# Regrouping the message stage of a graph kernel: two runs of 32 pairs per tile instead of eight groups of eight

### Which function is being tuned?

```python
# first layer (4 bases, 8 edge types)
Hb = jnp.einsum('ni,bio->bno', h, V)
coef = w_comp[etype]
m = coef[:, 0][:, None] * Hb[0][src]
for b in range(1, nb):
    m = m + coef[:, b][:, None] * Hb[b][src]
m = m * norm[:, None]
agg = jax.ops.segment_sum(m, dst, num_segments=n_nodes)
hn = jax.nn.relu(agg + h @ loop_w + bias)
y = hn @ ffn_w.T + ffn_b + h
...
x = _layernorm(x + layer0(x, ...), axis=-1)
x = _layernorm(x + layer1(x, edge_index, ...), axis=-1)   # two transformer convs with a ReLU between
```

### What was edited?

The eight periods become two phases. In each phase TensorE does 32 pairs in one run, in groups of four pairs ("fours"), each group into a pair of PSUM banks; three pairs of banks are used in turn (six banks; four before), and ScalarE empties them while TensorE goes on. Then come 25 chunks of sums: in the first phase those of the second half of tile u, in four parts with the count transposes between them, then the transposes of the digits and codes of the next tile; in the second phase those of the first half of tile w, in three parts, with the layer's small matmuls between them. The small PSUM results, which had three banks, now share one, so TensorE waits for ScalarE's logarithm of one piece (`read`) before it writes the next piece of counts or the codes. VectorE builds four units ahead instead of two, with as many buffers as before, and its small work moves to other places; the two bias rows 1 and 2 stand together after the last unit of a tile. The first square root on GpSimd moves into the middle of the coefficients.

```diff
-GROUP, PERIODS, BUFS, AHEAD = 8, 8, 4, 2
+GROUP, UNITS, BUFS, AHEAD = 8, 8, 4, 4
+FOURS = 2 * UNITS
...
-PARTS = (0, 6, 12, 18, T)
+PARTS = ((0, 7, 14, 20, T), (0, 9, 18, T))
...
-        psP, psG, psT, psK = ps[0:4], ps[4], ps[5], ps[6]
-        psM = ps[7]
-        psD = psM[:, 128:256].bitcast(BF16).rearrange("p (c n) -> p c n", n=128)
-        psC = psT[:, :].bitcast(BF16).rearrange("p (h n) -> p h n", n=128)
+        psP, psG, psM = ps[0:6], ps[6], ps[7]
+        psD = psM[:, 384:512].bitcast(BF16).rearrange("p (c n) -> p c n", n=128)
+        psC = psM[:, :].bitcast(BF16).rearrange("p (h n) -> p h n", n=128)
+        acc, psY, psX = psM[:, 256:256 + R], psM[0:R, 0:D], psM[:, 128:128 + R]
...
-                if inside(t - 5):
-                    root(t - 5, 1 - par, 0)
+                def first_root():
+                    if inside(t - 5):
+                        root(t - 5, 1 - par, 0)
+
                 if inside(t - 2):
-                    coefs(t - 2, par)
+                    coefs(t - 2, par, first_root)
...
-                    v.wait_ge(pairs_ok, n - (BUFS - 1))
+                    v.wait_ge(pairs_ok, (n - (BUFS - 1)) * 2)
...
-                for k in range(PERIODS):
+                for k in range(UNITS):
                     if k == 0 and inside(z):
+                        first(z, 1 - par)
+                    if k == 2 and inside(z):
                         second(z, 1 - par)
-                    if k == 6 and inside(z):
+                    if k == 4 and inside(z):
                         third(z, 1 - par)
+                    if k == 4 and inside(u):
+                        bias_row(u, 3)
...
-                    if k - 1 in RUN_AT and inside(u):
-                        bias_row(u, RUN_AT[k - 1])
-                    if k == 7 and inside(u):
-                        first(u, par)
-                    if k < PERIODS - AHEAD and inside(w):
+                    if k == UNITS - 1 and inside(t - 1) and (not is_int(t) or t > 2):
+                        slot_kinds(t - 1, 1 - par)
+                    if k < UNITS - AHEAD and inside(w):
                         build_hot(w, 1 - par, k + AHEAD)
-                    if k >= PERIODS - AHEAD and inside(w + 1):
-                        build_hot(w + 1, par, k + AHEAD - PERIODS)
-                    if k == PERIODS - 1 and inside(t - 1):
+                    if k >= UNITS - AHEAD and inside(w + 1):
+                        build_hot(w + 1, par, k + AHEAD - UNITS)
+                    if k == 2 and inside(u):
+                        bias_row(u, 0)
+                    if k == 3 and inside(u):
+                        bias_row(u, 1)
+                        bias_row(u, 2)
...
+            def turn_digits(s, par):
+                pe.wait_ge(kinds_ok, s + 1)
+                for c in range(2):
+                    last = nc.tensor.transpose(psD[:, c, :], digits[par][:, c, :, :].rearrange("p q n -> p (q n)"), eye16[:, :])
+                last.then_inc(digits_ps, 1)
+
             def turn_codes(s, par):
...
                 for b in range(BASES):
-                    nc.tensor.transpose(psK[:, 128 * b:128 * (b + 1)], codes[par][:, b, :, :].rearrange("p q n -> p (q n)"), eye[:, :])
-                if s >= 2 if is_int(s) else True:
-                    pe.wait_ge(h_ok, s - 1)
-                for c in range(2):
-                    last = nc.tensor.transpose(psD[:, c, :], digits[par][:, c, :, :].rearrange("p q n -> p (q n)"), eye16[:, :])
+                    last = nc.tensor.transpose(psM[:, 128 * b:128 * (b + 1)], codes[par][:, b, :, :].rearrange("p q n -> p (q n)"), eye[:, :])
                 last.then_inc(codes_ps, 1)
...
+            def pair_products(w, side):
+
+                for g in range(UNITS * side, UNITS * (side + 1)):
+                    unit, bank = g // 2, g % 3
+                    at = unit % BUFS
+                    if g % 2 == 0:
+                        pe.wait_ge(built, w * UNITS + unit + 1)
+                    if g >= 3:
+                        pe.wait_ge(evac_ok, w * FOURS + g - 2)
+                    elif w >= 1:
+                        pe.wait_ge(evac_ok, (w - 1) * FOURS + (16, 14, 15)[g])
+                    for i in range(4 * g, min(4 * g + 4, PAIRS)):
+                        for q in range(2):
+                            own = slice(SLOTS * q, SLOTS * (q + 1))
+                            last = nc.tensor.matmul(psP[2 * bank + q][0:R, 128 * (i % 4):128 * (i % 4) + COLS], L[own, at, i % GROUP, :],
+                                                    Hw[own, at, i % GROUP, 0:COLS], start=True, stop=True)
+                    last.then_inc(pairs_ok, 1)
...
+            def read(u, i):
+
+                if inside(u):
+                    pe.wait_ge(ln_ok, u * PIECES + i + 1)
+
             def step(t, par):
                 w, u, z = t - 3, t - 4, t - 5
+                if inside(w):
+                    pair_products(w, 0)
+                if inside(z):
+                    pe.wait_ge(y_ok, z + 1)
+                if u == 0:
+                    pe.wait_ge(turned_ok, len(TURNS) + 1)
+                if inside(u):
+                    for i in range(3):
+                        if i > 0:
+                            read(u, i - 1)
+                        turn_counts(u, i)
+                        sums(u, 1, i)
+                    read(u, 2)
+                    turn_counts(u, 3)
+                if inside(w + 1):
+                    turn_digits(w + 1, par)
+                if inside(u):
+                    sums(u, 1, 3)
+                if inside(w + 1):
+                    read(u, 3)
+                    pe.wait_ge(digitsT_ok, w + 2)
+                    turn_codes(w + 1, par)
+
+                if inside(w):
+                    pair_products(w, 1)
+                    sums(w, 0, 0)
+                if inside(w + 1):
+                    pe.wait_ge(codesT_ok, w + 2)
+                if w == 0:
+                    turn_ffn(nc, pe, m, turned_ps, psM)
+                if inside(z):
+                    read(u, 3)
+                    pe.wait_ge(x_ok, z + 1)
+                    nc.tensor.transpose(psX, xnew[1 - par][:, :], eye[0:R, 0:R]).then_inc(x_ps, 1)
+                if inside(u):
+                    read(u, 3)
+                    pe.wait_ge(xt_ok, u + 1)
+                    pe.wait_ge(aggT_ok, u * 2 + 2)
+                    nc.tensor.matmul(acc, loopw[:, :], xt[:, :], start=True, stop=False)
+                    for b in range(BASES):
+                        last = nc.tensor.matmul(acc, V_b[:, b, :], aggT[:, b, :], start=False, stop=(b == BASES - 1))
+                    last.then_inc(m_ps, 1)
+                if inside(w):
+                    sums(w, 0, 1)
+                if inside(u):
+                    pe.wait_ge(h_ok, u + 1)
+                    if inside(z):
+                        pe.wait_ge(x_t_ok, z + 1)
+                    nc.tensor.matmul(psY, hT[:, :], ffnT[:, :], start=True, stop=True).then_inc(y_ps, 1)
+                if inside(w):
+                    sums(w, 0, 2)
             pipeline_loop(pe, step, AFTER, T)
...
-            def evacuate(w, k):
-                n, side = w * PERIODS + k, k // 4
-                act.wait_ge(pairs_ok, n + 1)
-                if k in (0, 4) and (not is_int(w) or w >= 1):
+            def evacuate(w, side):
+                if not is_int(w) or w >= 1:
                     act.wait_ge(agg_ok, w * 2 - 1 + side)
                     act.wait_ge((ctA_ok, ctB_ok)[side], w * PIECES)
-                for bank in range(4):
-                    q, at, c = place(k, bank)
-                    last = nc.scalar.copy(MT[side][:, at:at + 2 * c - 1:2, 0:COLS],
-                                          psP[bank][0:R, :].rearrange("p (i c) -> p i c", c=128)[:, 0:c, 0:COLS])
-                last.then_inc(evac_ok, 1)
+                for g in range(UNITS * side, UNITS * (side + 1)):
+                    act.wait_ge(pairs_ok, w * FOURS + (g + 1))
+                    for q in range(2):
+                        at, c = place(g, q)
+                        last = nc.scalar.copy(MT[side][:, at:at + 2 * c - 1:2, 0:COLS],
+                                              psP[2 * (g % 3) + q][0:R, :].rearrange("p (i c) -> p i c", c=128)[:, 0:c, 0:COLS])
+                    last.then_inc(evac_ok, 1)
 
...
+                if inside(u):
+                    sums_out(u, 0)
+                if inside(w):
+                    evacuate(w, 0)
+                if inside(u):
+                    logs(u, 0)
+                    nc.scalar.copy(xt[:, :], xT[:, bass.ds(u * R, R)]).then_inc(xt_ok, 1)
+                    logs(u, 1)
+                    logs(u, 2)
+                if inside(w + 1):
+                    act.wait_ge(digits_ps, w + 2)
+                    if not is_int(w) or w >= 1:
+                        act.wait_ge(built, w * UNITS)
+                    for q in range(2):
+                        own, pick = slice(SLOTS * q, SLOTS * (q + 1)), slice(q, q + 2 * PAIRS - 1, 2)
```

(168 more changed lines are left out.)

### What does the profiler show before the change?

The page is one execution under the profiler, slowest core; times in us unless marked ns, Lnnn a source line. Parts: engine busy times, 40 slices in busy tenths (PEclk is TensorE's granted clock), DMA queues, the critical chain, the costliest instruction groups (busy, mean ns, idle before and its releaser), DMA issues. The chain is left out here.

```text
span 2085.2 us, 52834 instructions
## 1 busy us (share of the span) xinstructions
PE 2001.2 (96%) x19165; PEld 1649.6 (79%) x19165; DVE 1504.1 (72%) x4141; ACT 1299.2 (62%) x2275; POOL 702.3 (34%) x802
## 2 busy tenths in 40 slices
PE   1899999999999999999997999999999999999998
PEld 1788888888888888888885777777777677777777
DVE  3878788888878887888754666666664677666665
ACT  1476766676666766666662666666665566666665
POOL 3667567756765776567510000000000000000000
PEclk8799999999999999999999999999999999999999
DMA  3011111111111111111112222222211222222220
GB/s 81 6 47 52 53 39 48 53 51 38 48 53 51 38 48 53 51 38 49 46 45 95 97 90 92 92 92 92 84 70 63 82 85 98 99 99 99 99 99 8
DMA packets 43018, 137.00 MB, mean 66 GB/s; under 512 B 9190, under 2 KB 24359, under 8 KB 36484
## 3 DMA queue, kind: packets, MB, share of 16 engines
q1 hardware_dynamic: 38484, 128.24, 17.1%
q0 software_dynamic: 4400, 6.80, 1.4%
HBM read 91.83 MB, written 43.20 MB: 65 GB/s over the span
## 5 line engine op out<-in xcount | busy, mean ns | idle before, releaser
L839 PE MATMUL ps<-matrixT,x_rows 125*128 125x256 f32 (+1 forms) x2500 | 579.9, 383 | 1.7 <-ACT aggT L930 1.7
L1632 DVE CUSTOM_DVE_ANT_0 scores_l<-ps,bias_rows_l 125x500 f32<-125x500 f32 (+1 forms) x700 | 396.6, 619 | 212.0 <-issue 212.0
L911 ACT COPY matrixT<-ps 125x500 f32<-125x500 f32 (+2 forms) x800 | 395.8, 583 | 201.1 <-PE ps L827 197.4
L839 PEld LDWEIGHTS ps<-matrixT,x_rows 125*128 125x128 f32 x2500 | 459.4, 190 | 68.1 <-issue 2.0
L827 PE MATMUL ps<-high_weights,low_onehot 64*125 64x125 f32 x6300 | 404.6, 279 | 12.5 <-ACT matrixT L911 8.8
L1537 ACT COPY weightsT_l<-ps 125x500 f32<-125x500 f32 x400 | 229.7, 575 | 289.0 <-PE ps L1464 288.4
L827 PEld LDWEIGHTS ps<-high_weights,low_onehot 64*125 64x125 f32 x6300 | 366.8, 189 | 47.4 <-issue 29.7
L1464 PEld LDWEIGHTS ps<-eye,scores_l 125*125 125x125 f32 x2500 | 288.1, 189 | 119.1 <-issue 103.7
L1529 ACT ACTIVATE scores_l<-scores_l,neg_max_l 125x1500 f32<-125x1500 f32 x200 | 318.0, 1594 | 20.2 <-DVE neg_max_l L1667 20.2
L1464 PE MATMUL ps<-eye,scores_l 125*125 125x125 f32 x2500 | 325.5, 281 | 5.3 <-ACT weightsT_l L1537 2.7
L1449 PE MATMUL ps<-kT_l,q_tile_l 64*125 64x500 f32 (+1 forms) x1400 | 317.5, 565 | 6.3 <-DVE chunk_max_l L1632 4.4
(11 more groups left out here) (152 smaller groups left out, 1734.5 us busy)
## 6 DMA issues: line engine op xcount, KB each, us to landing
bias_rows_l<-bias SPq DMA_DIRECT2D x50, 1562.5 KB, 6.7
bias<-bias SPq DMA_DIRECT2D x75, 500.0 KB, 2.6
x_rows<-in_x SPq DMA_DIRECT2D x1, 1562.5 KB
bias<-bias SPq DMA_DIRECT2D x25, 62.5 KB
x<-x_rows SPq DMA_DIRECT2D x25, 62.5 KB
x_rows_l<-x SPq DMA_DIRECT2D x25, 62.5 KB
out<-rows_l SPq DMA_DIRECT2D x25, 62.5 KB
dst_int<-in_dst SPq DMA_DIRECT2D x1, 402.8 KB
```

What stands on the lines that cost most here:

```text
L839: last = nc.tensor.matmul(psG[:, BASES * SPLIT * side:BASES * (SPLIT * side + SIDE[side])], x[:, h, :], MT[side][:, 0:SIDE[side], BASES * ...
L911: last = nc.scalar.copy(MT[side][:, at:at + 2 * c - 1:2, 0:COLS], psP[bank][0:R, :].rearrange("p (i c) -> p i c", c=128)[:, 0:c, 0:COLS])
L1632: V.tensor_tensor_reduce(S[par][:, hd, lo:hi], psS[2 * ((par + j) % 2) + hd][0:R, 0:cw[j]], bias[par][0:R, lo:hi], 1.0, FLOOR, ALU.add, AL ...
```

### What were the times without the change?

| | before |
|---|---|
| median of three runs | 2085.98 us |
| profiled execution | 2087.14 us |
| its span | 2085.2 us |
| TensorE matmul busy | 2001.2 us (96%) |
| VectorE busy | 1504.1 us (72%) |
| ScalarE busy | 1299.2 us (62%) |
| GpSimd busy | 702.3 us (34%) |
| line 839, sums (2500 instructions) | 579.9 us busy |
| line 827, pair products (6300 instructions) | 404.6 us busy |

### What happened to the run time?

Run time went down by 1.8%.

The kernel with two phases takes 2049.76 us (2047.83 to 2049.78, four runs) against 2086.1 us beside it: ratio 0.9821, 95% interval 0.9807 to 0.9836. It is 36 us faster, where 2105 us was forecast.

A forecast was written before the change was run, and what follows sets the result against it. TensorE was taken to bound the kernel now, and a new loop through VectorE after the change: 2 + 19 + 1.3 + 20 = 42.3 us a step, about 0.8 us longer, +20 us over 25 steps; 2105 us, range 2060 to 2140.

The forecast's parts named there:

- What bounds the stage: In the message stage TensorE sets the pace, busy for all 41.5 us of a step at full granted clock.
- what is saved: TensorE's switching between runs: eight become two, about 1.1 us saved per step, perhaps 1.5 us; TensorE alone then needs 40.2 us.
- The loop through VectorE: From freed buffers through VectorE's work and the last logarithm to TensorE's second burst: 42.3 us a step, about 0.8 us longer.
- the stretch of VectorE: Four units at about 3 us, two bias rows of about 1.4 us, some 5 us of searches and norms: about 19 us.
- the small work: VectorE's searches and norms, counted beside the units and bias rows in each step: some 5 us.
- The other side: VectorE's instructions nearer their shortest times, 17 us for its stretch, TensorE saturated at 40.2 us: about 2054 us; faster 0.30.

### Why was the prediction wrong?

- **What bounds the stage: right; what is saved: right in its sum, less so in its parts.** The forecast said that TensorE is saturated and that fewer changes between short runs would bring its step to about 40.2 us. It came to 39.86 us, against 41.47 us before, and TensorE still shows no idle time in it. **This is the main cause of the 36 us.** With the long runs of pairs cut into eights again and the sums put between them, and with the banks and buffers of the changed kernel, the step went back to 41.60 us and the kernel to 2093.95 us, no faster than the kernel before (2087.12 us beside it): 1.74 us for 12 more changes of kind, 0.145 us net for each. The forecast took 1.1 us from the pairs and perhaps 0.4 us more from the sums. The pairs gave 0.55 us, as the second long run of a step takes 7.56 us, no less than its pairs took before; the sums gave 0.59 us, and the transposes and small matmuls 0.46 us, for which the forecast had nothing. So it is in part luck that the sum came out near. The shares of the sums and of the small matmuls were read from the timelines and not isolated. The pairs use 64 rows of the array and the sums all of it. The Trainium skill, "TensorEngine Tiling (Array Packing)", section Key Properties, says that changing the tiling mode drains TensorE; that each change has a price here is consistent with it, and no run separates a drain from other costs of a change.
- **The loop through VectorE: the mechanism was right, one term was mis-sized, and that decided the sign.** In the changed kernel VectorE can build the next units only when TensorE has used the first unit of a long run of pairs; the last logarithm of a tile waits for a bias row that VectorE does behind these units, and TensorE's codes and its second run of pairs wait for that logarithm. The forecast added 2 us to the first free unit, 19 us of VectorE's work up to that bias row, 1.3 us to the second run and 20 us of TensorE from there to 42.3 us a step. Three of these came out as forecast (2.06, about 1.3 and 20.0 us). **The step that failed is the stretch of VectorE: 16.5 us and not 19 us.** With that the loop is about 39.6 us, without the 0.29 us by which the logarithm ends before TensorE needs it, and so it holds TensorE back little.
- **The loop is real.** One added VectorE instruction of 1.05 us inside the stretch made the kernel 2065.83 us, with 18.1 us of waits of TensorE for that logarithm; the same instruction in a gap of VectorE left it at 2049.35 us. Moving the bias row forward by one unit brought 4.3 us (2045.47 us), so in the changed kernel the loop holds back little, but not nothing.
- **Why 19 us was wrong.** The forecast took mean durations from the kernel before (a unit 3.1 us, a bias row 1.4 us, where the row that it read says 1.49 us), as if they were the instructions' own. For the small work it took some 5 us and named no row; these instructions took 5.5 us in a step of the kernel before. Its items come to 19.5 to 20 us, not 19 us. In the changed kernel the four units took 10.6 us, the two bias rows 2.3 us and the small work 3.6 us. The older durations contain the time in which GpSimd's arithmetic runs beside them: one instruction of the norm took 1.23 us with GpSimd's arithmetic beginning beside it and 0.54 us after the change. The change moved that arithmetic: in the step shown GpSimd finishes its coefficients at 629.18, in the first half of the stretch (621.79 to 638.27), and then has only small operations and gathers, so the first two units took 2.83 and 3.10 us, but the third 2.63 us and the last, smaller one 2.03 us. With four GpSimd additions put back into the stretch it took 19.8 us, and the kernel 2153.15 us. The Trainium skill, "SBUF — State Buffer", section Who interferes with whom, says that a VectorE instruction with two inputs in SBUF contends with a GpSimd instruction that reads SBUF; the run with the additions agrees, with a bias row at 2.03 us instead of 1.19 us.
- **The other side was named and priced well.** The one sentence on how it could get faster had 17 us for the stretch, TensorE saturated and 2054 us, close to what happened; it got a chance of 0.30. The range, 2060 to 2140 us, did not reach that case.

### What carries over to other kernels?

Where TensorE is saturated, count how often it changes between kinds of matmul, here between matmuls of 64 rows and of all 128, and gather each kind into long runs; in this kernel a change cost 0.145 us net, and by the estimate about 0.19 us by itself. A long run can lose time in turn where its results are not taken away fast enough, as the second one did here. Before a loop through another engine is summed from mean durations, look at what ran beside those instructions, and whether it will still run beside them after the change: a difference of 2.5 us in one term turned the sign. An engine with much idle time can still be critical in one stretch, and the same added instruction can cost 16 us there and nothing in a gap.

### What was not expected of the hardware?

- VectorE and GpSimd slow each other, by enough to decide the time: the one-hot of a unit took 1.19 us alone and up to 2.06 us beside GpSimd's arithmetic, and GpSimd's 128x512 multiplication 1.06 us and up to 1.9 us (the last with GpSimd's additions put in).
- A one-hot of eight pairs (1.45 us) added to VectorE ahead of the stretch, in front of a wait of VectorE, cost 14 us (2063.63 us). The trace puts it down to GpSimd, whose first two groups of coefficients beside it took 8.3 us instead of 7.5 us and so ran further into the stretch that counts, which took 17.2 us; that way is read from the trace, and borne out by the run with GpSimd's additions and by the like instruction in a gap of VectorE, which cost nothing, but not isolated by itself.
